# Gate's two expansions on different array rows, and score banks for the second halves of beta and decay

**Profile.** One profiled execution on the slowest core, in us unless ns is written; L12 is line 12 of the kernel. 1 busy time (PEld: TensorE's weight loads), 2 busy tenths in 40 slices (PEclk: granted clock), 3 DMA queues, 4 the chain that ended last, 5 costly groups with the idle time before them and its releaser, 6 DMA issues.

```text
span 2622.0 us, 225147 instructions
## 1 busy us (share of the span) xinstructions
PE 2288.4 (87%) x102472; PEld 1721.9 (66%) x102472; DVE 1601.7 (61%) x3940; ACT 1618.0 (62%) x3048; POOL 458.8 (17%) x555
## 2 busy tenths in 40 slices
PE   6788898999988899998999998989999988999785
PEld 2556666666666666666676666666666666766573
DVE  2456366666556676656666665666666566666533
ACT  3556466666666666656666666666666666666543
POOL 1011111111111111111111111111111111111210
PEclk7879899999999999999999999999999999999987
DMA  3244455534555554455554455555445555534541
GB/s 95 74 110 121 110 148 148 141 104 127 145 141 151 137 141 111 132 138 146 144 137 118 124 145 146 148 141 142 113 129 143 145 148 148 136 103 132 140 125 41
DMA packets 692934, 338.90 MB, mean 129 GB/s; under 512 B 551794, under 2 KB 651728, under 8 KB 692816
## 3 DMA queue, kind: packets, MB, share of 16 engines
q1 hardware_dynamic: 692816, 337.67, 48.2%
HBM read 35.57 MB, written 16.78 MB: 20 GB/s over the span
## 4 chain that ended last, share of the span: by engine, by line
PE 86%; issue 10%; DVE 2%; ACT 1%; DMA 1%; SPq 0%; ACTq 0%; DVEq 0%
PE bank L570 14%; PE bank L733 13%; PE bank L712 11%; PE bank L704 8%; PE bank L724 7%; PE bank L716 5%; PE bank L593 5%; PE bank L683 5%; PE bank L622 5%; PE bank L643 3%; PE bank L577 3%; PE bank L694 2%; PE bank L602 2%; PE bank L587 2%; PE bank L584 2%
## 5 line engine op out<-in xcount | busy, mean ns | idle before, releaser
L473 POOL TENSOR_TENSOR state<-moved,edge 128x512 f32<-128x512 f32 x252 | 292.3, 1160 | 1821.9 <-DVE moved L1093 1821.9
L712 PE MATMUL bank<-parts,w_now 32*32 32x64 f32 x16512 | 420.1, 223 | 4.8 <-DMA w_now<-w_row 3.6
L570 PE MATMUL bank<-x_col,w_kqv 128*128 128x512 f32 x768 | 370.6, 619 | 48.5 <-issue 47.9
L856 ACT ACTIVATE parts<-bank,cf 128x256 f32<-128x256 f32 x512 | 214.6, 470 | 319.5 <-DVE o_col L1087 310.7
L716 PE MATMUL bank<-aq_now,delta 32*32 32x16 f32 x16512 | 403.7, 179 | 9.2 <-issue 9.2
L716 PEld LDWEIGHTS bank<-aq_now,delta 32*32 32x32 f32 x16512 | 391.7, 110 | 6.7 <-issue 6.7
L712 PEld LDWEIGHTS bank<-parts,w_now 32*32 32x32 f32 x16512 | 377.2, 110 | 17.1 <-issue 5.0
L733 PE MATMUL bank<-uq_now,s_now 32*32 32x24 f32 x32768 | 362.2, 189 | 14.5 <-issue 14.4
L733 PEld LDWEIGHTS bank<-uq_now,s_now 32*32 32x32 f32 x32768 | 337.1, 107 | 24.1 <-issue 18.2
L1116 DVE COPY_PREDICATED aq<-ci,bank 128x128 f32<-128x128 int32 x256 | 77.1, 301 | 410.3 <-PE bank L704 276.7
L1087 DVE TENSOR_TENSOR o_col<-qs,bank 128x64 f32<-128x64 f32 x512 | 89.5, 216 | 388.6 <-PE bank L716 384.7
(11 more groups left out here) (99 smaller groups left out, 3814.1 us busy)
## 6 DMA issues: line engine op xcount, KB each, us to landing
s_now<-state SPq DMA_DIRECT2D x256, 256.0 KB
uq_now<-uqv SPq DMA_DIRECT2D x256, 192.0 KB
t_now<-t_t SPq DMA_DIRECT2D x256, 128.0 KB, 2.0
w_now<-w_row SPq DMA_DIRECT2D x256, 128.0 KB
uq_a<-uqv SPq DMA_DIRECT2D x64, 384.0 KB
low<-uqv SPq DMA_DIRECT2D x64, 384.0 KB
x_col<-in_xt_dram SPq DMA_DIRECT2D x32, 512.0 KB, 5.8
w_a<-w_col SPq DMA_DIRECT2D x64, 256.0 KB
```

Source lines behind the costliest of these rows:

```text
L473: pool.tensor_tensor(state[:, qc, :, :, :].rearrange("p m b v -> p (m b) v"), moved[m % 2][:, :, :, :].rearrange("p m b v -> p (m b) v"), ...
L570: mm = pe.matmul(ps[:, :], w_kqv[:, a, w, f * P:(f + 1) * P], x_col[:, a, :], start=a == 0, stop=a == KT - 1)
L712: pe.matmul(ds_bank[quarter(h), m, :, :].rearrange("p b v -> p (b v)"), w_now[quarter(h), m, :], parts[quarter(h), m, :, :].rearrange("p b ...
L856: act.activation(parts[:, :, b, :], p2_bank, ACT.Copy, scale=cf[:, C_TAKE + b:C_TAKE + b + 1])
```

**Timings so far.**

| what | before |
|---|---|
| time, median of 3 runs | 2630.47 us (2616.48 to 2632.16) |
| span of the profiled execution | 2622.0 us |
| PE busy | 2288.4 us (87%) |
| PEld busy | 1721.9 us (66%) |
| VectorE (DVE) busy | 1601.7 us (61%) |
| ScalarE (ACT) busy | 1618.0 us (62%) |
| GpSimd (POOL) busy | 458.8 us (17%) |
| mean granted TensorE clock | 0.950 |
| chain that ended last | PE 86%, issue 10%, DVE 2%, ACT 1%, DMA 1% |

**Reference program.**

```python
f = x @ Wf1 @ Wf2                        # 256 -> 32 -> 256
log_f = jax.nn.log_sigmoid(f)            # decay
beta = jax.nn.sigmoid(x @ Wbeta) * 2.0   # 256 -> 8, one number a head
...
# scan over tokens with k, v, q, log_f, beta gives out
gate = x @ Wog1 @ Wog2                   # 256 -> 32 -> 256
y = out * jax.nn.sigmoid(gate)
```

**Patch.** Gate's narrow rows are projected twice: the stacked projection becomes 128 wide, with gate's columns again at rows 96 to 127 (rows 72 to 95 are a filler from the same weight). Gate's first half is expanded from rows 32 to 63, its second from rows 96 to 127. The second halves of beta and decay go to banks 3 and 4 instead of the ring, which then has two fills fewer; matmuls that use these banks wait for the matching drains. The solve's scratch tile `prod` shares memory with a staging tile of the scores.

```diff
@@ fills of the ring
-             for i in range(2) for s in ((some,) if isinstance(some, str) else some) if i < STAGES[s][1]]
+             for i in range(2) for s in ((some,) if isinstance(some, str) else some)
+             if i < (1 if s in ("beta", "f") else STAGES[s][1])]
@@
-        w_small = sb("w_small", [P, KT, SMALL])
+        w_small = sb("w_small", [P, KT, P])
@@
-        prod = sb("prod", [P, 2, 256])
...
+        prod = uq_a[0].rearrange("p q c -> p (q c)")[:, 0:512].rearrange("p (a c) -> p a c", a=2)
@@ def bank
+            if i == 1 and stage in ("beta", "f"):
+                return psum[3 if stage == "beta" else 4]
             return psum[5 + AT[(stage, i)] % RING]
@@ early loads
+                 (w_small[:, :, SMALL:3 * HD], wog1.rearrange("(a p) n -> p a n", p=P)[:, :, 0:3 * HD - SMALL]),
+                 (w_small[:, :, 3 * HD:P], wog1.rearrange("(a p) n -> p a n", p=P)),
...
+                 (w_second[3 * HD:P, :], wog2),
@@ def claim
                 if i >= 2:
-                    pe.wait_ge(drained["nt"].handle, drained["nt"].at(j + 1, 4 * GB))
+                    if there(j + 2):
+                        pe.wait_ge(drained["f"].handle, drained["f"].at(j + 2, HF))
+                    else:
+                        pe.wait_ge(drained["nt"].handle, drained["nt"].at(j + 1, 4 * GB))
+                    return bank(stage, i)
+                if i == 1 and stage in ("beta", "f"):
+                    if there(j + 1):
+                        pe.wait_ge(drained["nt"].handle, drained["nt"].at(j + 1, 4 * GB))
                     return bank(stage, i)
@@
-            def expand(j, stage, lo, hi):
-                for f in range(HF):
-                    ps = claim(j, stage, f)
-                    pe.matmul(ps[:, :], w_second[lo:hi, f * P:(f + 1) * P], small[lo:hi, :],
-                              start=True, stop=True).then_inc(filled[stage].handle, 1)
+            def expand_gate(j):
+                for f, rows in ((0, slice(HD, 2 * HD)), (1, slice(3 * HD, P))):
+                    ps = claim(j, "gate", f)
+                    pe.matmul(ps[:, :], w_second[rows, f * P:(f + 1) * P], small[rows, :],
+                              start=True, stop=True).then_inc(filled["gate"].handle, 1)
@@ dense1_more
-                        mm = pe.matmul(ps[0:SMALL, :], w_small[:, a, :], x_col[:, a, :], start=a == 0, stop=a == KT - 1)
+                        mm = pe.matmul(ps[:, :], w_small[:, a, :], x_col[:, a, :], start=a == 0, stop=a == KT - 1)
@@ first_pair
+                    if k == 0:
+                        pe.wait_ge(drained["f"].handle, drained["f"].at(j + 1, HF))
@@ ScalarE
-                    act.activation(small[0:SMALL, :], bank("small", 0)[0:SMALL, :],
+                    act.activation(small[:, :], bank("small", 0)[:, :],
```

More of the change, by code:

```diff
@@ L635, in dense1 @@
                 if there(j + 1):
-                    expand(j, "gate", HD, 2 * HD)
+                    expand_gate(j)
             def dense1_more(j):
```

**Estimate beforehand.** The prediction took TensorE alone to bound the kernel where the change acts. Gate and beta/decay savings summed to 0.9 to 1.7 us a group, middle 1.25, times 32 groups 40 us: 2590 us, range 2560 to 2618.

**After the run.** New time over old: 0.9672, so faster.

| what | before | after |
|---|---|---|
| time, median | 2631.31 us (2616.48 to 2638.50, 4 runs) | 2539.39 us (2534.97 to 2542.35, 4 runs) |
| span of the profiled execution | 2622.0 us | 2540.3 us |
| PE busy | 2288.4 us | 2217.9 us |
| DVE, ACT busy | 1601.7, 1618.0 us | 1602.5, 1617.1 us |
| mean granted TensorE clock | 0.950 | 0.962 |

The ratio is 0.9672, 95% interval 0.9627 to 0.9717: 92 us faster, where 40 were forecast and the range ended at 2560.

A forecast was written before the change was run, and what follows sets the result against it.

The forecast's parts named there:

- The two edits: Gate, beta and decay stages: 0.9 to 1.7 us a group saved, middle 1.25, 40 us over 32 groups.
- the gate on two sets of rows: Gate stage: halves on separate rows take 0.96 us plus a tail against 1.97 us, gaining 0.5 to 0.9 us.
- the removed wait ahead of decay's second half: Beta and decay stage: idle banks remove a 0.66 us wait for ScalarE per group; 0.4 to 0.8 us come back.
- Fewer low-row stretches could save more, but I count nothing firm for it: TensorE's clock, halved soon after the gate's 32-row matmuls in one group: fewer such stretches might save more; nothing counted.
- The wider projection adds almost nothing: Stacked projection: wider, it has the same 512 moving columns, so almost no added time.
- The rival, that a bunched gate makes the clock fall in most groups: Gate: clock drops lose about 3 us in ten more groups, DMA arrivals take some gain; about 2640 us; chance unstated.

**Why the prediction was wrong.**

The kernel ran in 2539 us where 2590 was forecast (range 2560 to 2618), a gain of 92 us instead of 40. The main cause of the gain is less TensorE time on the path that sets the end, in three pieces. The two edits themselves save 41 us at full clock. Faster local transfers (SBUF to SBUF), which the forecast did not have, save 15 us. The rest, 26 us of the 82 between the profiled executions (36 of the 92 between the medians), is for the most part TensorE running less often at half clock (1.2 GHz), for which the forecast had put nothing: in groups 3 to 29 of the 32 groups of tokens it was 24 us instead of 89, which accounts for 23 to 24 us.

- **The two edits: right.** I had 0.5 to 0.9 us a group for the gate on two sets of rows and 0.4 to 0.8 us for the removed wait ahead of decay's second half, 1.25 us in the middle. Measured at full clock: the gate's slot is shorter by 0.70 us, the slot of beta and decay by 0.58 us, together 1.28 us or 41 us over 32 groups. Both lie on the path that sets the end, as argued. With the gate's edit alone the kernel took 2566 us, about 22 us less than with both edits undone (ratios 0.9770 and 0.9849).
- **"Fewer low-row stretches could save more, but I count nothing firm for it": the step that failed.** The direction was right, the size was put at nothing. One group had been read; over groups 3 to 29 the kernel before spends 89 us at half clock, all of it beginning behind the start of the gate or of beta and decay. That was in the trace and could have been summed. This term alone carries the time out of the range: with the old addresses put back, so without the faster transfers, the changed kernel still took 2552 us against 2628 us of the kernel before on the same chip, 77 us where 40 were forecast, with 14 us at half clock instead of 89. A serial gate from 32 rows left 17 to 99 us of half clock in its slot in four kernels, the pair on two sets of rows none but for one drop of 3.4 us in eight executions. With a serial gate of equal length over all 128 rows, zeros in the others, there was none either, and 2559 us instead of 2597. So at equal length the number of working rows decides. Whether a shorter stage from 32 rows would be safe was not tried.
- **"The wider projection adds almost nothing": right for the projection, wrong for what it moves; the second term that was missing.** The wider weight tile shifts all working tiles by 64 bytes modulo 512, the source of the score transfers from 448 to 384. By that the packets of 384 bytes of the local transfers take 22.1 instead of 25.6 ns, and the first score stage of each group waits 0.47 us less, 15 us in all. Moving the tiles by 64 bytes in the kernel before, with no instruction changed, made it 37 us faster (2627 to 2590 us), 15 us by this wait and about 18 by fewer clock drops; putting the changed kernel back to the old addresses brought 25.6 ns and the wait back. There the place cost only 9 us. I had looked only at the instructions of the diff and not at what its memory does to addresses.
- **The rival, that a bunched gate makes the clock fall in most groups: refuted.** No drop behind the gate was left in groups 3 to 29. Nor did transfers eat the gain: the stacked projection behind the gate still starts 0.26 us after the scores.
- **Still open: why the number of drops depends so much on where the groups fall in time.** With the banks' edit alone its slot was shorter by 0.57 us than with both edits undone, and yet the kernel was no faster (2597 against 2589 us, on two chips), since half-clock time behind the unchanged gate rose from 17 to 99 us. The same kernel profiled twice had 24 and 44 us. For that reason the three pieces are not fixed prices of the edits, and a part tried alone can look harmful.

**What to carry to other kernels.**

Sum the half-clock time by stage over the whole trace before forecasting a change to short, low-row matmuls; where a stage of few rows precedes it, put its halves on separate rows, or fill the rows with zeros where they cost nothing (beta from 32 instead of 8 rows gave the fastest version, 2529 against 2539 us on one chip). When a change resizes a tile, read the addresses of all tiles behind it and the packet times of the local transfers: 64 bytes were worth 37 us in the kernel before and about 9 in the changed one. Judge two edits together as well as alone, since clock drops do not add. Profile a kernel more than once before its drops are compared with another's: the same kernel showed 24 and 44 us of them.

**What the runs showed of the hardware.**

- TensorE's granted clock fell to 1.2 GHz during or right behind 1.97 us of serial matmuls over 32 rows that kept the engine busy (99 us at half clock in 27 groups at worst, 17 at least). The same stage over 128 rows, most of them zero weights, gave 0 us in both kernels that had it.
- In this kernel a drop of 3.4 us cost 1.2 us (0.35 us per microsecond at half clock), one of 6.8 us behind the gate 2.6 to 3.0 us (0.42), and not 0.5: part of the time is issue gaps, and these do not stretch (0.01 us at half clock in one group where another had 0.24 at full clock).
- A local transfer's packet of 384 bytes took 25.6 ns with its source at 448 modulo 512 and 22.1 to 22.8 ns at 384, 320 and 0; one of 256 bytes took 20.1 ns against 17.3 to 18.3 ns in the same kernels. Source and target moved together.
- Two float32 expansions (four records of 512 columns) took 1.24 us on separate rows and 1.97 us on the same rows.
